# Attention and expert layer on eight cores: the row of maxima in two transfers, added behind a key tile in a pair's first step, with other banks and orders

### What is the reference?

```python
xn = layernorm(x)                                   # x: 1 x 2048 x 128
q, k, v = (heads(xn @ W) for W in (Wq, Wk, Wv))     # 16 heads of 64
scores = einsum('bhqd,bhkd->bhqk', q, k) + position_bias   # by bucket of key - query
ctx = einsum('bhqk,bhkd->bhqd', softmax(scores, axis=-1), v)
s = ctx @ Wo

gates = softmax(top_k(xn @ Wr + br, 2))             # 2 of 8 experts, spread to dense_gates
h = relu(einsum('td,edh->teh', xn, W1) + b1)        # all 8 experts are computed
out = einsum('te,teo->to', dense_gates, einsum('teh,eho->teo', h, W2) + b2)
result = x + s * silu(out)
```

### What was edited?

The row goes in two transfers, one a head, with the 256 values of a head in the order of `nm` (partition first, then query tile); the product with `LIFT` reads `MR` in the other order to make up for it. The product with `LIFT` is a function of its own, `shift_scores`; in step 0 of every pair but the first it comes behind the first key tile of values. The blocks of keys are in another order: the near blocks fall into steps 0 (next), 1 (previous) and 4 (own) where they were in 2, 4 and 1. The jobs of the steps are placed anew, and the first pair has orders of its own, which hold the last jobs of the setup (`down.7`, `bias2`, `sum.6`, `sum.7`, `sum_bias`). The second layer's result and the third small bank are in `CT` instead of `DB[1]`, and every second first-layer product goes to `DB[1]` instead of `CT`.

```diff
--- before.py
+++ after.py
@@ -30,7 +30,7 @@
 STEPS = NT // 2
 NSTEP = NPAIR * STEPS
 
-KEY_ORDER = [2, 0, 1, 3, 7, 4, 5, 6]
+KEY_ORDER = [1, 7, 2, 3, 0, 4, 5, 6]
 NEAR_STEPS = [KEY_ORDER.index(block) for block in (0, 1, STEPS - 1)]
 OWN, NEXT, PREV = NEAR_STEPS
 
@@ -83,7 +83,7 @@
 TENSOR_ORDER = jobs(
     "xq.0 warm.0 u.0 warm.1 warm.2 u.1 a.0 a.1 up.0 warm.3 route.0 x.0 q.0 up.1 down.0 a.2 a.3 x.1 x.2 k.0 q.1 up.2 "
     "b.0 k.1 x.3 up.3 k.2 k.3 m.0 down.1 m.1 b.1 m.2 down.2 m.3 m.4 m.5 up.4 m.6 down.3 m.7 up.5 m.8 down.4 gt.0 "
-    "m.9 m.10 q.2 m.11 down.5 m.12 m.13 q.3 m.14 up.6 m.15 k.4 k.5 up.7 down.6")
+    "m.9 m.10 q.2 m.11 down.5 m.12 m.13 q.3 m.14 up.6 m.15 k.4 k.5 down.6 up.7")
 SCALAR_ORDER = jobs(
     "own.0 w.0 xq.0 u.0 u.1 stats.0 stats.1 a.0 norm.0 w.1 hidden.0 a.1 padded.0 x.0 q.0 exp.0 a.2 w.2 a.3 x.1 w.3 "
     "x.2 k.0 q.1 hidden.1 b.0 b.1 k.1 xh.0 x.3 k.2 w.4 k.3 w.5 hidden.2 b.2 b.3 hidden.3 hidden.4 hidden.5 w.6 gt.0 "
@@ -92,7 +92,7 @@
     "own.0 stats.0 xq.0 stats.1 scale.0 a_low.0 scale.1 norm.3 a_low.1 shift.0 x_low.0 q_low.0 compare.0 a_low.2 "
     "a_low.3 lift.0 x_low.1 x_low.2 k_low.0 pick.0 q_low.1 k_low.1 x_low.3 sum.0 k_low.2 m_max.0 k_low.3 m_max.1 "
     "sum.1 m_max.2 m_max.3 sum.2 m_max.4 m_max.5 sum.3 m_max.6 m_max.7 m_max.8 sum.4 m_max.9 q_low.2 m_max.10 "
-    "m_max.11 m_max.12 m_max.13 sum.5 q_low.3 m_max.14 m_max.15 combine.0 xh_low.3 k_low.4 k_low.5 sum.6 xh_low.2")
+    "m_max.11 m_max.12 m_max.13 sum.5 q_low.3 m_max.14 m_max.15 combine.0 xh_low.3 k_low.4 k_low.5 xh_low.2")
 POOL_ORDER = jobs(
     "w_low.0 marks.0 w_low.1 norm.1 norm.2 w_low.2 v.0 w_low.3 w_low.4 w_low.5 w_low.6 w_low.7 xh_low.0 xh_low.1")
 SCALAR_LOADS = jobs(
@@ -102,8 +102,8 @@
     "w1.5 w2.3 w2.4 w1.6 w2.5 w1.7 w2.6 tables.1 tables.2 w2.7 row.0")
 
 TENSOR_STEPS = [[jobs(slot) for slot in step.split("|")] for step in (
-    "max.0||", "max.1|keys_first.1|keys_second.1", "|max.2|", "max.3||",
-    "max.4 out_first.0|out_second.0|max.5", "|max.6|max.7", "||", "keys_first.0|keys_second.0|")]
+    "||max.0", "max.1|keys_first.1|keys_second.1 max.2", "||max.3 max.4", "||max.5",
+    "|out_first.0 out_second.0|", "|max.6|max.7", "||", "keys_first.0||keys_second.0")]
 SCALAR_STEPS = [jobs(step) for step in (
     "exp.0 high.0", "exp.0 high.0 k_high.1", "exp.0 ctx.0 high.0", "exp.0 high.0",
     "exp.0 high.0", "exp.0 high.0", "exp.0 high.0", "exp.0 high.0")]
@@ -111,14 +111,20 @@
     "k_high.0", "", "", "",
     "", "", "", "")]
 VECTOR_STEPS = [jobs(step) for step in (
-    "k_low.0", "max.0 near.0", "max.1 near.0", "k_low.1 ctx.0",
-    "max.2 max.3 near.0 max.4 heads.0", "heads.1 max.5 max.6 max.7", "combine.0", "")]
-
-TENSOR_EARLY = [jobs(step) for step in ("down.7 bias2.0", "", "")]
-SCALAR_EARLY = [jobs(step) for step in ("", "", "")]
-VECTOR_EARLY = [jobs(step) for step in ("sum.7 sum_bias.0", "", "")]
-
-SHARES = [job for job in TENSOR_ORDER + sum(TENSOR_EARLY, []) if job[0] in ("down", "bias2")]
+    "near.0", "k_low.0 max.0 near.0", "max.1 max.2 k_low.1", "ctx.0 max.3 max.4",
+    "near.0", "max.5 heads.0 heads.1 max.6", "max.7 combine.0", "")]
+
+FIRST_TENSOR_STEPS = [[jobs(slot) for slot in step.split("|")] for step in (
+    "max.0||down.7", "keys_first.1|max.1|keys_second.1 bias2.0", "max.2|max.3|", "max.4||",
+    "max.5 max.6||", "|max.7|", "keys_first.0||", "keys_second.0||")]
+FIRST_SCALAR_STEPS = [jobs(step) for step in (
+    "exp.0 high.0", "exp.0 k_high.1 high.0", "exp.0 high.0", "exp.0 high.0",
+    "exp.0 high.0", "exp.0 high.0", "exp.0 high.0", "exp.0 high.0")]
+FIRST_VECTOR_STEPS = [jobs(step) for step in (
+    "sum.6 near.0", "max.0 sum.7 near.0 max.1", "sum_bias.0 k_low.1 max.2", "",
+    "max.3 max.4 near.0", "max.5 max.6 max.7 combine.0", "", "")]
+
+SHARES = [job for job in TENSOR_ORDER + [job for step in FIRST_TENSOR_STEPS for slot in step for job in slot] if job[0] in ("down", "bias2")]
 
 def small_jobs(order):
 
@@ -140,7 +146,7 @@
     return g > 0
 
 
-TWO_BANK_JOBS = [(kind, i, g) for g in range(NPAIR) for slots in TENSOR_STEPS for slot in slots for kind, i in slot
+TWO_BANK_JOBS = [(kind, i, g) for g in range(NPAIR) for slots in (TENSOR_STEPS if g else FIRST_TENSOR_STEPS) for slot in slots for kind, i in slot
                  if kind in ("max", "keys_first", "out_first") and exists(kind, i, g)]
 
 
@@ -160,9 +166,9 @@
         ST, CT = ps("ST", 2 * CH), ps("CT", 2 * CH)
         DB = [ps("DB0", 2 * CH), ps("DB1", 2 * CH)]
 
-        UP = [ST, CT]
-        YB = DB[1][:, CH:2 * CH]
-        SMALL_BANKS = [DB[0][:, 0:CH], DB[0][:, CH:2 * CH], DB[1][:, 0:CH]]
+        UP = [ST, DB[1]]
+        YB = CT[:, CH:2 * CH]
+        SMALL_BANKS = [DB[0][:, 0:CH], DB[0][:, CH:2 * CH], CT[:, 0:CH]]
 
         share = lambda *job: SHARES.index(job)
         bank_of = lambda *job: SMALL_BANKS[SMALL.index(job) % 3]
@@ -203,6 +209,7 @@
         y, ey = t_("y", [P, QT, D]), t_("ey", [P, QT, D])
 
         mx, mxb, nm = t_("mx", [P, 2, QT, STEPS]), t_("mxb", [P, 2, QT, STEPS]), t_("nm", [P, 2 * QT], F32R)
+
 
         MR, LIFT = t_("MR", [P, 2, NQ], F32R), t_("LIFT", [P, STEPS, NPAIR], F32R)
         far_h, far_l, marks = t_("far_h", [P, STEPS, H], F32R), t_("far_l", [P, STEPS, H]), t_("marks", [P, 3])
@@ -324,9 +331,7 @@
 
                     sp.wait_ge(nm_ready, g + 1)
                     for h in range(2):
-                        for t in range(QT):
-                            sp.dma_start(raw(MR[h * DK + ONE:h * DK + ONE + 1, g % 2, t * P:(t + 1) * P]),
-                                         raw(nm[:, h * QT + t:h * QT + t + 1])).then_inc(row_in, 16)
+                        sp.dma_start(raw(MR[h * DK + ONE:h * DK + ONE + 1, g % 2, :]), raw(nm[:, h * QT:(h + 1) * QT])).then_inc(row_in, 16)
 
                 def load_first_tables(p):
                     if p == 0:
@@ -599,11 +604,16 @@
                             for r in range(2):
                                 nc.tensor.matmul(ST[:, r * CH + i * NQ:r * CH + (i + 1) * NQ], keys[lane(r), tile], qs[lane(r), g, :],
                                                  start=k == i == 0, stop=False, skip_group_check=True)
+
+                def shift_scores(n):
+
+
+                    g, s = divmod(n, STEPS)
                     if s == 0:
-                        pe.wait_ge(row_in, 16 * 2 * QT * (g + 1))
+                        pe.wait_ge(row_in, 16 * 2 * (g + 1))
                     for r in range(2):
                         nc.tensor.matmul(ST[:, r * CH:(r + 1) * CH], LIFT[lane(r), s, g:g + 1].to_broadcast([DK, P]),
-                                         MR[lane(r), g % 2, :].unsqueeze(1).to_broadcast([DK, 2, NQ]),
+                                         MR[lane(r), g % 2, :].rearrange("k (p t) -> k t p", t=QT).unsqueeze(1).to_broadcast([DK, 2, QT, P]),
                                          start=False, stop=True, skip_group_check=True).then_inc(st_ready[r], 1)
 
                 def values(n, i):
@@ -615,7 +625,7 @@
                             if g:
                                 pe.wait_ge(ctx_saved, g)
                             else:
-                                pe.wait_ge(h_ready, E * NJ)
+                                pe.wait_ge(y_read, len(SHARES))
                                 pe.wait_ge(xparts, NC)
                                 pe.wait_ge(ones_ready, 2)
                         wait_low_parts(pe, n)
@@ -633,7 +643,7 @@
 
                     k = TWO_BANK_JOBS.index(job)
                     if k == 1:
-                        pe.wait_ge(y_read, len(SHARES))
+                        pe.wait_ge(h_ready, E * NJ)
                     if k >= 2:
                         kind, i, g = TWO_BANK_JOBS[k - 2]
                         if kind == "max":
@@ -704,18 +714,22 @@
                 pe.wait_ge(gT_saved, 1)
                 for n in range(NSTEP + LAG):
                     g, s = divmod(n, STEPS)
-                    slots = TENSOR_STEPS[s] if n < NSTEP else [[], [], []]
+                    slots = (TENSOR_STEPS if g else FIRST_TENSOR_STEPS)[s] if n < NSTEP else [[], [], []]
+                    late = s == 0 and 0 < n < NSTEP
                     if n < NSTEP:
                         scores(n)
-                    if n < LAG:
-                        for kind, i in TENSOR_EARLY[n]:
-                            setup[kind](i)
+                        if not late:
+                            shift_scores(n)
                     for i in range(3):
                         for kind, j in slots[i]:
-                            if exists(kind, j, g):
+                            if kind in setup:
+                                setup[kind](j)
+                            elif exists(kind, j, g):
                                 work[kind](j, g)
                         if i < 2 and n >= LAG:
                             values(n - LAG, i)
+                        if i == 0 and late:
+                            shift_scores(n)
 
                 if len(TWO_BANK_JOBS) >= 2:
```

(20 more changed lines are left out.)

### What does the profiler show before the change?

The page is one execution under the profiler, slowest core; times in us unless marked ns, Lnnn a source line. Parts: engine busy times, 40 slices in busy tenths (PEclk is TensorE's granted clock), DMA queues, the critical chain, the costliest instruction groups (busy, mean ns, idle before and its releaser), DMA issues.

```text
span 288.8 us, 6258 instructions; the slowest of 8 cores (282.7 to 288.8 us)
## 1 busy us (share of the span) xinstructions
PE 254.3 (88%) x2422; PEld 205.8 (71%) x2422; DVE 198.8 (69%) x377; ACT 186.9 (65%) x234; POOL 178.6 (62%) x157
## 2 busy tenths in 40 slices
PE   0787689998679899989999999999899999978992
PEld 0166578977558687868887788888778787855872
DVE  3386456789488568937967794787679579905584
ACT  2248468546277768767785967777596678658750
POOL 1408703005349948867887689688768968874551
PEclk9999979999999999999999999999999999999998
DMA  5868602560003000300300030021000000000000
GB/s 105 213 172 221 236 2 74 129 179 3 0 1 82 4 0 7 75 3 2 78 5 0 2 83 0 2 54 28 4 0 2 1 2 5 0 3 0 2 0 18
DMA packets 17549, 13.00 MB, mean 45 GB/s; under 512 B 10040, under 2 KB 14912, under 8 KB 17520
## 3 DMA queue, kind: packets, MB, share of 16 engines
q1 hardware_dynamic: 16752, 12.44, 17.6%
q10 hardware_dynamic: 768, 0.16, 0.3%
HBM read 12.38 MB, written 0.20 MB: 44 GB/s over the span
## 4 chain that ended last, share of the span: by engine, by line
PE 44%; DVE 26%; DMA 12%; SPq 7%; issue 5%; ACT 4%; ACTq 0%; DVEq 0%
PE CT L626 15%; DVE mx L1086 9%; PE ST L600 9%; DMA MR<-nm 6%; SPq L328 5%; DVE mxb L1095 4%; PE ST L605 4%; DMA W<-in_w 4%; DVE acc L1153 3%; PE DB L672 3%; PE DB L549 3%; PE DB L655 3%; DMA ident<-in_ident 2%; ACT PR L844 2%; PE DB L442 1%
## 5 line engine op out<-in xcount | busy, mean ns | idle before, releaser
L413 POOL TENSOR_TENSOR PL<-PR,PH 128x512 fp32r<-128x512 f32 x120 | 153.4, 1304 | 57.7 <-ACT PH L851 57.2
L844 ACT ACTIVATE PR<-ST 128x1024 f32<-128x1024 f32 x64 | 65.7, 1026 | 53.8 <-PE ST L605 29.7
L851 ACT ACTIVATE PH<-PR 128x1024 fp32r<-128x1024 f32 x64 | 67.8, 1060 | 6.3 <-PE CT L626 0.4
L1086 DVE TENSOR_REDUCE mx<-DB 128x4 f32<-128x1024 f32 x56 | 67.3, 1221 | 1.8 <-PE DB L655 0.7
L626 PE MATMUL CT<-PH,xh 64*128 64x512 f32 x256 | 52.6, 405 | 0.6 <-DVE PL L1173 0.6
L626 PE MATMUL CT<-PH,xl 64*128 64x512 f32 x256 | 50.6, 389 | 0.0
L626 PE MATMUL CT<-PL,xh 64*128 64x512 f32 x256 | 50.4, 388 | 0.0
L600 PE MATMUL ST<-Qh,K 64*128 64x256 f32 x384 | 40.2, 286 | 3.8 <-ACT PR L844 2.8
L600 PEld LDWEIGHTS ST<-Qh,K 64*128 64x128 f32 x384 | 31.5, 184 | 12.3 <-ACT PR L844 8.8
L382 POOL TENSOR_TENSOR W1S<-W,W1S 128x512 fp32r<-128x512 f32 x8 | 10.2, 1276 | 41.9 <-ACT W1S L789 41.8
L605 PE MATMUL ST<-MR,LIFT 64*128 64x512 f32 x128 | 26.0, 402 | 7.1 <-DMA MR<-nm 7.1
(11 more groups left out here) (160 smaller groups left out, 417.8 us busy)
## 6 DMA issues: line engine op xcount, KB each, us to landing
W<-in_w SPq DMA_DIRECT2D x16, 256.0 KB, 4.9
tab<-bias_by_distance SPq DMA_DIRECT2D x8, 384.0 KB, 3.4
edge<-bias_by_distance SPq DMA_DIRECT2D x16, 90.0 KB, 3.5
xe<-in_x SPq DMA_DIRECT2D x2, 512.0 KB, 11.0
PR<-in_wqT SPq DMA_DIRECT2D x1, 512.0 KB, 13.3
PR<-in_wvT SPq DMA_DIRECT2D x1, 512.0 KB, 9.1
PR<-in_wkT SPq DMA_DIRECT2D x1, 512.0 KB, 9.2
PR<-in_wo SPq DMA_DIRECT2D x1, 512.0 KB, 11.0
```

The source lines that it names most:

```text
L413: nc.gpsimd.tensor_tensor(PL[:, n % RS, :, h, :], PR[:, n % RP, :, h, :], raw(PH[:, n % RS, :, h, :]), ALU.subtract).then_inc(lo_done, 1)
L844: nc.scalar.activation(PR[:, n % RP, :, :, :].rearrange("p i h q -> p h i q"), ST[:, :].rearrange("p (h i q) -> p h i q", i=2, h=2), ACT.E ...
L851: nc.scalar.activation(PH[:, n % RS, :, :, :], PR[:, n % RP, :, :, :], ACT.Copy).then_inc(hi_done, 1)
L1086: nc.vector.reduce_max(mx[:, :, t, 2 * c:2 * c + 2], place_of("max", j, g)[:, :].rearrange("p (h s k) -> p h s k", h=2, s=2), AX).then_inc ...
```

### How fast was the old version?

| what | value |
|---|---|
| time, median of 3 runs | 303.12 us (293.65 to 303.94) |
| the profiled execution's own time | 290.65 us |
| its span, slowest core | 288.8 us (cores 282.7 to 288.8) |
| TensorE matmul busy | 254.3 us, 88% |
| VectorE busy | 198.8 us, 69% |
| ScalarE busy | 186.9 us, 65% |
| GpSimd busy | 178.6 us, 62% |
| chain that ended last, by engine | PE 44%, DVE 26%, DMA 12%, SPq 7%, issue 5%, ACT 4% |

### What did the forecast say?

TensorE was taken as nearly full, its 7.1 us of waits for the row being about all the steady pairs could give. Terms -6 + 5 + 3.5 - 2 - 2 made about -1.5 us; forecast 300 us, range 288 to 304.

### Did it help?

The edit cost 2.6% of the run time.

The changed kernel took 299.8 us, median of 4 runs (298.92 to 300.84), and is slower: 1.0261 times the kernel before, 95% interval 1.0212 to 1.031, some 7.6 us over 292.2. The median of before, 298.38 us with the runs taken beside it, holds two executions of about 303 us in which one die was held back; the ratio leaves such runs out.

What follows compares the result with a forecast made beforehand.

Steps and rivals of the forecast that it cites:

- The product with LIFT was taken to cost what it did: TensorE's product adding the row to the scores: taken at 0.49 us, with no term for a longer product.
- Two saved issues and the hidden trip: Between pairs: two issues of 0.59 us fewer and one key tile during the trip take 6 us off 7.1.
- With the late product and an edge block of bias in the first step: Step 0: bias and exponential outlast TensorE's remaining work, 0.7 us of new wait in each of 7 pairs, 5 us.
- The own block of bias in the fifth step: Step 4: VectorE's 1.22 us block moves from step 1 to less covering work, costing 0.5 us a pair, 3.5 us.
- Relief in the step that loses its edge block: The step that no longer holds an edge block of bias gives back 2 us.
- The first pair gives 2 us: First pair: its waits of 0.97 and 1.47 us should largely go, saving 2 us.
- The strongest way to slower: Maxima bunched in steps 1 to 3 delay step 4's exponential and two banks, over 1 us a pair, ending near 310 us.

### Why was the prediction wrong, point by point?

Forecast were no change (a sum of about -1.5 us) and 300 us within 288 to 304. The kernel took 299.8 us, but that the 300 was met is luck: it was reckoned from a time of before near 303 us, while the ratio, 1.026 (1.021 to 1.031), sets the kernel before at 292.2 us. The change made it slower by 7.6 us, which had been given a chance of 0.15.

**The main cause of the measured outcome is the new layout of the row, which makes the product that adds it slower, together with the later place of this product.** The row came in two transfers, so that the product had to read every second value (a stepped read), and in a pair's first step it was moved behind a key tile of values. With only the layout put back (four transfers, read in order), all the rest of the change took 292.46 us, 0.9999 of the kernel before (0.9966 to 1.0032): the 7.3 us are gone. What the stepped read costs depends on what stands around it:

- in the kernel before, alone: 1.0011 (0.9975 to 1.0047);
- in the kernel before, with the late product and nothing else of the change: 300.02 us, 1.0273 (1.019 to 1.0355), the whole slowdown;
- in the changed kernel with only the late product undone: 1.0143 (1.0063 to 1.0224), against 1.0009 (0.9965 to 1.0054) with the row in order too, so 2.9 us by itself; the late product adds another 4.2 us.

Now the steps of the prediction:

- **The product with LIFT was taken to cost what it did.** This is the step that failed. The sum counted the saved issues and not the new view through which the product reads the row. Its median rose from 392 to 612 ns, 0.22 us in each of 64 steps, 14 us of work for TensorE, which was busy 24 to 25 of every 25 us already; 7.3 us of it came out in the time. The term was not mis-sized: it was missing, though the view stands in the diff. Without it the sum, -1.5 us, is close to the rest of the change, which is worth nothing either way, but only as a sum, as the next points show.
- **Two saved issues and the hidden trip take away 6 of the 7.1 us of waiting for the row.** The wait went to zero in the changed kernel. But the stepped read with two transfers did that alone, in the kernel before too: the row comes sooner, and the longer products put off its use. Nothing was left for the late product to hide. With the row read in order and in four transfers, 2.0 to 3.4 us of it remained with the late product and 6.2 us without.
- **With the late product and an edge block of bias in the first step, 0.7 us of waiting for the exponential in each of 7 pairs, 5 us.** The wait is there at that size: undoing the late product in the changed kernel took the waits from 5.8 to 1.1 us and gave back 4.2 us. The edge block is the smaller part of it: in the kernel before, which has none in this step, the late product brought 3.3 us of such waits (2.7 to 6.0). The size is partly luck, as 0.7 us was read as the time from the product to the bias. It is VectorE's idle time; the product had begun at 88.02 us and the bias at 88.54, 0.52 us later (timeline of the kernel before):

```profile
88.02 0.39 PE L605 MATMUL ST<-MR,LIFT 64*128 64x512 f32 x2
...
88.54 0.35 DVE L1116 TENSOR_TENSOR ST<-ST,edge 128x180 f32<-128x180 f32 x1 [0.71 <-PE ST L605]
```

With the row read in order the late product paid for itself: 292.46 us with it and 292.75 without, the steady pair 26.3 us both ways.
- **The own block of bias in the fifth step costs 0.5 us a pair.** It costs TensorE nothing that the trace shows. With the row in order, the exponential of a fifth step, behind the block, ends at 167.42 us, and the values run on until the next scores start at 167.57; from 100 to 250 us the list of waits has six waits of the scores for an exponential, all at the first step of a pair. From product to product the step takes 3.68 us against 3.77 before, though two maxima products of 0.23 us each have left it; the 0.4 us too much have another reason: the two output products now stand in one slot, and the second waits for the first. Both take 1.2 us (165.55 to 166.78), against 0.8 us when values stood between them (166.04 to 166.50 and 167.29 to 167.65). First the kernel before, then the changed one with the row in order:

```profile
166.04 0.71 PE L690 MATMUL DB<-B,ctx_s 64*128 64x129 f32 x8
166.50 0.49 PE L626 MATMUL CT<-PH,xh 64*128 64x512 f32 x2
...
165.55 0.61 PE L702 MATMUL DB<-B,ctx_s 64*128 64x129 f32 x8
166.35 0.68 PE L702 MATMUL DB<-B,ctx_s 64*128 64x129 f32 x7 [0.19 <-PE DB L702]
166.40 1.02 ACT L860 ACTIVATE PR<-ST 128x1024 f32<-128x1024 f32 x1 [1.62 <-DVE ST L1131]
...
167.57 0.44 PE L607 MATMUL ST<-Qh,W1S 64*128 64x256 f32 x4
```

- **Relief in the step that loses its edge block gives back 2 us.** There was nothing to give back: from 100 to 250 us the kernel before has no wait of the scores for the exponential in its list. From product to product this step, the third, takes 3.28 us with the row in order against 2.82, with one more maxima product of 0.23 us in it.
- **The first pair gives 2 us.** It fell from 28.4 to 25.9 us with the row in order, 2.5 us; in the changed kernel, with the stepped read, to 27.1. This and 0.6 to 0.7 us more in each steady pair (25.7 to 26.3 us) cancel, which is why the rest of the change is worth nothing either way. In the list of waits, the steady pairs newly have one of the output products (0.2 us a pair) and those of maxima products for VectorE (another 0.2 us).
- **The strongest way to slower** was to be late maxima ahead of the own block. The fifth step shows nothing of that size. The late product in the first step with slow products everywhere is what came true.

Why does the same longer product cost 0.3 us in one kernel and 7.3 us in another? From 100 to 250 us TensorE was idle for 4.6 us in the kernel before, and its list of waits has the wait for the row there, 4.6 us, and nothing else. Longer products use up such time, since all that they do is arrive later at a row that would not have been there. With the stepped read TensorE was idle for 0.01 us in the same stretch, and a steady pair grew by 0.7 us for 1.8 us of work. The late product makes another wait, behind the product: scores wait for an exponential that waits for the product. Longer products can't use that up, as they delay the exponential by as much: in the orders of the changed kernel this wait came to 5.4 us with the product at 392 ns and to 5.8 us with it at 612. So the late product cost nothing while it took the place of the row's wait, and 0.7 to 1.0 us a pair once the row was there anyway.

On the slow product the Trainium skill, page "SBUF — State Buffer", section "Door 1: The DMA port swizzle (why `[64,N]` ≈ `[32,N]`)", says that two accesses within a 16-byte line keep the full rate, so that fp32 may be stepped for free up to that. The step here is 8 bytes, two values in such a line, and the product still took 612 ns against 392; the measurement decides. The view also has one level more than the old one. Whether the step or the level costs the time was not separated.

The Trainium skill, page "Advanced Engine Details and Errata", section "SBUF Cachelines", says that the tolerance for a step depends on the type; no run here shows that, as the row was read in one type only.

Still open: the profiled runs put the stepped read alone at some 2 us (medians of the cores' spans 289.1 against 286.8 us), the timed ones at 0.3 us, with an interval of about 1 us either way. Over all executions that the ratio uses, the median core's span was 289.0 against 287.8 us in the mean, 1.3 us more, and the slowest core's 0.6 us more, so the truth is likely some 1 us. Open too is why the same read costs 2.9 us in the new orders, where the product stands in the same place; where the last of the 1.8 us a pair goes in the kernel before; and what the late product costs there with the row in order, which was not run. The number of transfers was never changed without the order of reading.

### What carries over to other kernels?

When an edit to a transfer changes the view through which an engine reads the data, price the reading instruction anew, times its count; here one issue of 0.59 us a head and pair was saved against 0.22 us in each of 64 steps. Ask of each wait that is to be hidden whether it will still be there with the rest of the change, and on which side of the instruction its replacement lies: work put ahead of an arrival absorbs a wait, and work that others wait for passes its delay on. Try such edits one by one and then in twos, as here the stepped read alone made 1.001, the late product, tried in the new orders with the row in order, took 1.001 to 1.000, and both together made 1.027.

### What did the runs show of the hardware?

A product of 64 partitions by 512 columns took 392 ns at its median when its moving operand lay in order, and 612 ns when every second fp32r value was read, both in the kernel before and in the changed one, at a granted clock of 1.00, the level of 2.4 GHz. From the start of one such product to the next instruction it was 0.43 us (157.66 to 158.09 us) in a kernel with the stepped read, and 0.23 us (88.02 to 88.25 us) in the kernel before. I had not expected so small a step to cost anything.
